# The last item's output and feed in three parts instead of two, with the order of the work laid anew

## The edit

The last item is cut in three parts: tiles 0 and 1, tile 2, and tile 3, with a third feed stream E. TensorE turns tile 2's output back ahead of tile 3's output matmuls, and each part's result is added to x and fed by itself. SyncE's order gains one unit; the orders of the other four engines and the whole bank sequence are replaced; three of the four K units are gone, and the one that is left stands near the end of TensorE's order. Of the orders only the last lines are shown, and the bank sequence is left out.

```diff
--- before.py
+++ after.py
@@ -41,7 +41,6 @@
 STRIP_STEPS = [[(g, c) for g in range(s, OG, 4) for c in GROUP_CHUNKS[g]] for s in range(4)]
 OUTPUT_STEPS = [steps[n] for n in range(max(len(steps) for steps in STRIP_STEPS)) for steps in STRIP_STEPS if n < len(steps)]
 OW = HD + 1
-TURNS = ((0, 1), (2, 3))
 RING = 4
 
 
@@ -57,13 +56,18 @@
 
 def parts(it):
 
-    return ((0, 1), (2, 3)) if it is CROSS[-1] else (tuple(range(TILES)),)
+    return ((0, 1), (2,), (3,)) if it is CROSS[-1] else (tuple(range(TILES)),)
+
+
+def turns(it):
+
+    return parts(it) if it is CROSS[-1] else ((0, 1), (2, 3))
 
 
 
 
 Feed = namedtuple("Feed", "item part tiles")
-FEED_STREAMS = {"Z": [Feed(it, 0, parts(it)[0]) for it in CROSS], "W": [Feed(CROSS[-1], 1, parts(CROSS[-1])[1])]}
+FEED_STREAMS = {"Z": [Feed(it, 0, parts(it)[0]) for it in CROSS], **{k: [Feed(CROSS[-1], n, parts(CROSS[-1])[n])] for n, k in ((1, "W"), (2, "E"))}}
 
 
 def cross_groups(it):
@@ -84,12 +88,16 @@
         yield from ([(("PT", t, n), 1)] for n in range(len(CHUNKS)))
         if t == TILES // 2:
             yield [(("OX", 0), 1)]
+        if t == TILES - 1 and len(parts(it)) > 1:
+            yield [(("OX", 1), 1)]
         yield [(("O", t), 1)]
         if t == TILES // 2 and len(parts(it)) > 1:
             yield [(("OT", 0), 1)]
     if len(parts(it)) > 1:
         yield [(("Y", 0), 1)]
-    yield [(("OX", 1), 1)]
+        yield [(("OT", 1), 1)]
+        yield [(("Y", 1), 1)]
+    yield [(("OX", len(turns(it)) - 1), 1)]
     yield [(("OT", len(parts(it)) - 1), 1)]
     yield [(("Y", len(parts(it)) - 1), 1)]
 
@@ -131,7 +139,7 @@
 
 
 Warm = namedtuple("Warm", "item index count")
-WARM = [Warm(CROSS[0], 0, 4)]
+WARM = [Warm(CROSS[0], 0, 1)]
 
 
 def warm_groups(w):
@@ -142,58 +150,59 @@
     "sync":
...
-        "Z4 L2 U4 L1 U5 L1 U19 L1 U4 L1 Z3 W1 Z1",
+        "Z4 L2 U4 L1 U5 L1 U19 L1 U4 L1 Z3 W1 Z1 E1",
     "gpsimd":
...
-        "P1 X1 Z1 U2 X2 Z2 F2 Z1 X1 F1 X1 Z1 X2 Z2 X1 Z1 X2 Z2 W2 Z1 W2 Z2",
+        "X1 U2 X2 Z2 F2 Z1 F1 X2 Z1 X2 Z2 X1 Z1 X2 Z2 W2 Z1 E1 Z1 W2 Z1 E3",
     "tensor":
...
-        "V1 Z1 V2 Z1 V1 Z1 V4 Z1 V1 X1 V1 X2 V1 X1 V1 X1 V3 X2 V3 Z1 V1 Z2 X1 Z1 X1 V1 Z1 V9 Z2 V1 Z2 V2 Z1 V2 W3 Z3 W2 "
-        "Z2 W1 Z1",
+        "Z1 V2 Z1 V2 Z1 X1 Z2 F1 V1 F7 Z1 V2 Z1 V1 Z1 V1 Z1 V4 Z1 V1 X1 V1 X4 V1 X1 V1 X1 V4 K1 V2 Z2 X1 V1 Z1 X1 Z2 V8 "
+        "Z1 V1 Z1 V2 Z2 V2 Z1 V3 W1 V2 W1 Z4 W1 Z1 E2 Z1 W1 E2",
     "scalar":
...
-        "X1 V1 X1 V3 X1 V1 Z1 V3 X1 Z4 V4 X1 V5 Z2 V1 Z2 V1 W2 Z1 W1 Z2 W2 Z2",
+        "V1 X1 V1 X1 V4 X1 Z1 V2 X1 V1 Z3 V1 Z1 V3 X1 V3 Z1 V2 Z3 V3 W1 Z1 W1 Z3 W1 E2 Z1 E1",
     "vector":
...
-        "Z1 F2 Z3 F1 X1 Z1 V2 X4 V1 X1 Z1 X1 Z1 X3 Z2 X1 Z2 X2 Z5 V1 Z3 V2 Z2 V1 W3 Z1 W1 Z1 W2 Z2 W1 Z2 W2 Z2 W1 Z1",
+        "U1 X4 V1 Z2 U1 Z1 F1 X2 Z2 X2 Z1 X1 Z2 X1 Z1 F1 Z2 F2 Z3 F1 X1 Z1 V2 X4 V1 X1 Z1 X1 Z1 X3 Z2 X1 Z1 X1 Z2 X1 Z4 "
+        "V1 Z3 V2 Z2 V1 W1 Z1 W1 V1 W1 Z1 W1 V1 E1 Z2 W1 Z1 W1 Z1 E1 Z1 W1 Z1 E5 W1 Z1 E1",
...
@@ -719,18 +728,18 @@
                     yield
 
                 def turn_back(pair):
-                    for t in TURNS[pair]:
+                    for t in turns(it)[pair]:
                         pe.wait_ge(*ps.drained(it, "O", t))
                     to = opens(it, "OX", pair)
-                    for n, t in enumerate(TURNS[pair]):
+                    for n, t in enumerate(turns(it)[pair]):
                         for region in range(2):
-                            last = tr(to[:, tile(2 * n + region)], o_raw[:, n, region], ident)
+                            last = tr(to[:, tile(2 * n + region)], o_raw[:, t % 2, region], ident)
                     last.then_inc(ps.fill(it, "OX", pair), 1)
 
                 def turn(part):
                     some = parts(it)[part]
-                    for pair in range(2):
-                        if TURNS[pair][0] in some:
+                    for pair, turned in enumerate(turns(it)):
+                        if turned[0] in some:
                             pe.wait_ge(*ps.drained(it, "OX", pair))
                     to = opens(it, "OT", part)
                     for t in some:
@@ -758,6 +767,9 @@
                         yield
                     if t == TILES // 2:
                         turn_back(0)
+                        yield
+                    elif t == TILES - 1 and len(parts(it)) > 1:
+                        turn_back(1)
                         yield
                     for n in range(len(CHUNKS)):
                         pe.wait_ge(*ps.drained(it, "PT", t, n))
@@ -778,7 +790,11 @@
                 if len(parts(it)) > 1:
                     finish(0)
                     yield
-                turn_back(1)
+                    turn(1)
+                    yield
+                    finish(1)
+                    yield
+                turn_back(len(turns(it)) - 1)
                 yield
                 turn(len(parts(it)) - 1)
                 yield
@@ -1032,6 +1048,9 @@
                     if t == TILES // 2 and len(parts(it)) > 1:
                         turned(0)
                         yield
+                if len(parts(it)) > 1:
+                    turned(1)
+                    yield
                 turned(len(parts(it)) - 1)
                 yield
 
@@ -1287,25 +1306,26 @@
                     v.tensor_tensor(values, of, own_key.rearrange("p (n h) -> p n h", h=HP).unsqueeze(3).to_broadcast([P, len(PAIRS), HP, HD]),
                                     ALU.mult).then_inc(ps.empty(it, "VF"), 1)
                     yield
-                for pair in range(2):
+                for pair, some in enumerate(turns(it)):
                     if it.index:
                         dve.wait_ge(*ps.full(before(it), "Y", len(parts(before(it))) - 1))
                     dve.wait_ge(*ps.full(it, "OX", pair))
-                    o = ps.bank(it, "OX", pair).rearrange("p (n w) -> p n w", w=32)[:, :, 0:HP * OW].rearrange("p n (h w) -> p n h w", w=OW)
+                    o = ps.bank(it, "OX", pair)[:, 0:len(some) * OG * 32].rearrange("p (n w) -> p n w", w=32)[:, :, 0:HP * OW].rearrange("p n (h w) -> p n h w", w=OW)
                     if pair:
-                        dve.wait_ge(*ps.drained(it, "OX", 0))
+                        dve.wait_ge(*ps.drained(it, "OX", pair - 1))
                     elif it.index:
                         dve.wait_ge(*ps.drained(before(it), "OX", 1))
-                    sums = inv_sum.rearrange("p t (n h) -> p (t n) h", h=HP)
+                    sums = inv_sum[:, 0:len(some)].rearrange("p t (n h) -> p (t n) h", h=HP)
                     step(v.reciprocal(sums, o[:, :, :, HD]))
-                    v.tensor_tensor(o_out[:, TURNS[pair][0]:TURNS[pair][1] + 1].rearrange("p t (n h d) -> p (t n) h d", h=HP, d=HD), o[:, :, :, 0:HD],
-                                    sums.unsqueeze(3).to_broadcast([P, 2 * OG, HP, HD]), ALU.mult).then_inc(ps.empty(it, "OX", pair), 1)
-                    yield
-                    if pair == 0 and len(parts(it)) > 1:
-                        finish(0)
-                        yield
-                finish(len(parts(it)) - 1)
-                yield
+                    v.tensor_tensor(o_out[:, some[0]:some[-1] + 1].rearrange("p t (n h d) -> p (t n) h d", h=HP, d=HD), o[:, :, :, 0:HD],
+                                    sums.unsqueeze(3).to_broadcast([P, len(some) * OG, HP, HD]), ALU.mult).then_inc(ps.empty(it, "OX", pair), 1)
+                    yield
+                    if len(parts(it)) > 1:
+                        finish(pair)
+                        yield
+                if len(parts(it)) == 1:
+                    finish(0)
+                    yield
 
             def feed_units(stream, feed):
                 it, part, some = feed
```

More of the change, by code:

```diff
@@ L144 @@
     "sync":
-        "Z4 L2 U4 L1 U5 L1 U19 L1 U4 L1 Z3 W1 Z1",
+        "Z4 L2 U4 L1 U5 L1 U19 L1 U4 L1 Z3 W1 Z1 E1",
     "gpsimd":
[4 rows of a table removed]
[4 rows of a table added]
     "tensor":
[13 rows of a table removed]
-    "scalar":
[11 rows of a table removed]
-    "vector":
[8 rows of a table removed]
[13 rows of a table added]
+    "scalar":
[11 rows of a table added]
+    "vector":
[9 rows of a table added]
 }
 BANK_TURNS = (
[L190 to L196, removed]
+    "012345670213456021345734560425160735142675301426753601420754121362103765421035476012437625407162405271524701524735246102"
+    "473651032467510524056270532701356214761437602543762534621503624173625410736042153607136547215436210547603254034760531056"
+    "324671034715346216527523415720346573250412654730264571062310425736104253602340240327514203765142075603217654317604320620"
+    "157436021436053710453271046531274012657340126527346015462573626017631270463521706240162701367213657265435713507520467523"
+    "467512306726501372460352137605476320653261473207312407632547632017254170654137265041307426150374261503742603714503104310"
```

(2 more changed lines are left out.)

## The computation

```python
x = x + _L0_xattn_ref(_layernorm(x), ctx, ctx, ...)        # stage A
x = x + _L0_ffn_ref(_layernorm(x), ...)                    # two layers of windowed attention and gated feed
x = x + _L1_xattn_ref(_layernorm(x), ctx, ctx, bias, w_out)   # stage C
x = x + _L1_ffn_ref(_layernorm(x), w1, b1, w2, b2)            # stage C, the feed

def _L1_ffn_ref(x, w1, b1, w2, b2):
    def act_quant(x):
        scale = 127.0 / jnp.clip(jnp.max(jnp.abs(x), axis=-1, keepdims=True), 1e-05)
        return jnp.clip(jnp.round(x * scale), -128.0, 127.0) / scale
    def bitlinear(x, w, b):                                # weight_quant: w rounded to -1, 0, 1 times a scale
        return jnp.einsum('bsd,fd->bsf', act_quant(rmsnorm(x)), weight_quant(w)) + b
    return bitlinear(gelu(bitlinear(x, w1, b1)), w2, b2)   # 128 -> 512 -> 128
```

## The kernel as it stood

| | before |
|---|---|
| median of 3 runs | 570.77 us (568.08 to 570.9) |
| profiled execution, its own time | 568.24 us |
| its span | 566.3 us |
| mean granted TensorE clock | 0.964 |
| TensorE matmul busy | 511.6 us (90%) |
| VectorE busy | 430.8 us (76%) |
| ScalarE busy | 442.7 us (78%) |
| GpSimd busy | 390.1 us (69%) |
| chain that ended last | PE 73%, ACT 15%, DVE 7%, issue 3% |

### One profiled run, no edit

One profiled execution on the slowest core, in us unless ns is written; L12 is line 12 of the kernel. 1 busy time (PEld: TensorE's weight loads), 2 busy tenths in 40 slices (PEclk: granted clock), 3 DMA queues, 4 the chain that ended last, 5 costly groups with the idle time before them and its releaser, 6 DMA issues.

```text
span 566.3 us, 15006 instructions
## 1 busy us (share of the span) xinstructions
PE 511.6 (90%) x5639; PEld 369.0 (65%) x5644; DVE 430.8 (76%) x1070; ACT 442.7 (78%) x1174; POOL 390.1 (69%) x239
## 2 busy tenths in 40 slices
PE   6979999999999999999999999999999997877722
PEld 4557576786678677677667758757866784644602
DVE  3879999878786675774746888666886889788787
ACT  3366787989978899988699898798789967935823
POOL 2001579898999989988879899999869265324221
PEclk9999999999999999999999999999999999986955
DMA  8900011001100210200110200020002000000000
GB/s 295 423 8 10 16 38 27 22 3 39 29 2 2 52 47 2 66 2 2 32 37 1 67 1 3 20 59 22 3 19 60 21 21 2 1 19 1 2 19 20
DMA packets 12952, 21.47 MB, mean 38 GB/s; under 512 B 1488, under 2 KB 7504, under 8 KB 12752
## 3 DMA queue, kind: packets, MB, share of 16 engines
q1 hardware_dynamic: 12448, 20.25, 12.0%
q10 hardware_dynamic: 432, 0.25, 0.2%
HBM read 12.11 MB, written 1.05 MB: 23 GB/s over the span
## 4 chain that ended last, share of the span: by engine, by line
PE 73%; ACT 15%; DVE 7%; issue 3%; POOL 1%; DMA 1%; ACTq 0%; DVEq 0%; POOLq 0%
PE ps L843 10%; PE ps L937 6%; PE ps L901 6%; PE ps L912 5%; PE ps L756 5%; PE ps L890 5%; PE ps L771 5%; PE ps L704 5%; PE ps L871 4%; PE ps L856 4%; PE ps L883 4%; PE ps L944 3%; PE ps L716 2%; ACT probsT L1022 2%; PE ps L865 2%
## 5 line engine op out<-in xcount | busy, mean ns | idle before, releaser
L626 POOL TENSOR_TENSOR inv_norm<-guarded,minus_half 128x16 f32<-128x16 f32 x32 | 93.2, 2913 | 4.2 <-DVE guarded L1400 4.2
L1089 ACT ACTIVATE probs_l<-ps,neg_max_l 128x128 f32<-128x128 f32 x256 | 90.7, 389 | 6.2 <-DVE neg_max_l L1407 6.0
L630 POOL TENSOR_TENSOR rot_a<-rot_a,rot_b 128x1024 f32<-128x1024 f32 x32 | 75.7, 2364 | 0.0
L642 POOL TENSOR_TENSOR probs_l<-probs_l,row_sum_l 128x1024 f32<-128x1024 f32 x32 | 60.6, 1896 | 19.7 <-DVE row_sum_l L1415 19.6
L843 PE MATMUL ps<-w_qkv,hT_l 128*128 128x512 f32 x128 | 65.5, 606 | 0.0
L1391 DVE TENSOR_TENSOR rot_a<-ps,rot 128x512 f32<-128x512 f32 x64 | 43.8, 685 | 28.4 <-ACT squares L1072 27.4
L635 POOL TENSOR_TENSOR rot_a<-rot_a,inv_norm 128x1024 f32<-128x1024 f32 x32 | 60.9, 1902 | 2.2
L1089 ACT ACTIVATION_READ_ACCUMULATOR probs_l<-ps,neg_max_l 128x1 f32 x256 | 58.6, 229 | 0.0
L1407 DVE TENSOR_REDUCE neg_max_l<-ps 128x4 f32<-128x512 f32 x64 | 42.1, 683 | 21.0 <-PE ps L871 20.8
L1022 ACT ACTIVATE probsT<-ps 128x512 f32<-128x512 f32 (+1 forms) x96 | 46.7, 539 | 14.5 <-PE ps L756 14.3
L756 PE MATMUL ps<-ident,probs 128*128 128x128 f32 x320 | 49.4, 295 | 8.5 <-ACT probs L1003 8.5
(11 more groups left out here) (162 smaller groups left out, 1249.6 us busy)
## 6 DMA issues: line engine op xcount, KB each, us to landing
v_win<-v_win SPq DMA_DIRECT2D x56, 128.0 KB, 2.3
bias_t<-score_bias SPq DMA_DIRECT2D x1, 2464.0 KB, 17.0
layer_w<-layer SPq DMA_DIRECT2D x2, 900.0 KB, 10.7
w_qkv<-wqkv SPq DMA_DIRECT2D x2, 768.0 KB, 9.9
v_flat<-value_tables SPq DMA_DIRECT2D x4, 272.0 KB, 3.0
x_res<-x SPq DMA_DIRECT2D x4, 256.0 KB, 7.5
probs_l<-rot SPq DMA_DIRECT2D x1, 768.0 KB, 7.5
out<-x_res SPq DMA_DIRECT2D x3, 256.0 KB, 2.2
```

What stands on the lines that cost most here:

```text
L626: g.tensor_tensor(inv_norm[:, t], guarded[:, t], minus_half, ALU.pow).then_inc(norms_inverted.sem, 1)
L630: g.tensor_tensor(rot_a[:, t], rot_a[:, t], rot_b[:, t % 2], ALU.add).then_inc(rot_added.sem, 1)
L642: g.tensor_tensor(w, w, row_sum_l[:, t].unsqueeze(2).to_broadcast([P, LH, P]), ALU.mult).then_inc(probs_ready.sem, 1)
L1089: last = a(probs_l[:, t % 2, tile(hd)], ps.bank(it, "S", t, half)[:, tile(c)], ACT.Exp, bias=neg_max_l[:, t, hd:hd + 1], accum_out=row_sum ...
```

## A guess before measuring

TensorE bounds most of the span, a VectorE-led latency chain the tail. Gains of 2.1 and up to 2.7 us less 3.0 us added give about 1.8 us off 570.8: 569.0, taken as 569.2 us; range 564.5 to 574.0 us.

## Timing with the edit

Slower: a run takes 0.99% more time than it did.

| | before | after |
|---|---|---|
| median | 569.57 us (568.08 to 570.9, 4 runs) | 574.65 us (573.99 to 575.11, 4 runs) |
| ratio, 95% interval | | 1.0099 (1.0069 to 1.0129) |
| profiled execution, its own time | 568.24 us | 574.4 us |
| its span | 566.3 us | 572.6 us |
| mean granted clock | 0.964 | 0.956 |

The kernel became about 1% slower.

The account below looks back on a forecast made before the run.

Parts of the forecast that it names:

- What bounds the kernel: TensorE, 90% busy or more, bounds most of the span; in the tail a latency chain led by VectorE does.
- The small steps added, 3.0 us: Tail, VectorE: a third part repeats about fifteen small steps of 0.2 us, some 3 us, not shrinking with the tiles.
- The last chain shorter by 2.1 us: Last part, one tile instead of two: a Gelu, a Square, half the scaling and half the final step less, about 2.1 us.
- Up to 2.7 us of work moved into idle time: Tail: tile 2 is turned, projected and started before tile 3 is through, in VectorE's 2.7 us idle ahead of 535.7 us.
- The other side, 574 us: Tile 2's feed delays tile 3's output on VectorE some 3 us, middle loses 2 us; slower by over 0.5%: chance 0.23.
- Nothing from the rest of the order: Before the tail, the new order and bank sequence only shuffle small waits: 0 on average, some 3 us either way.
- The starting point: The kernel before, taken at 570.8 us, from which the forecast subtracted 1.8 us.

## Afterwards

### Why the prediction was wrong

The main cause of the loss is the third part's own small steps on VectorE, some 3.1 us of the 3.9 us that the end of the kernel became longer. The last item's output and feed were cut into three parts instead of two, and every part brings its own statistics, scales and step sizes. Most of them work on one, two or four numbers per partition, and their price hardly depends on how many tiles they serve. With three parts VectorE did 21 instructions (17 of them of this kind) and 3.0 us more between the last exponential and the last multiply-add, and that stretch grew from 34.4 to 38.3 us. Put back to two parts with all else as changed, the kernel took 569.53 us, no different from the kernel before (ratio 1.0009), and the stretch 34.4 us. With two parts and 17 small steps merely done twice it took 573.10 us. Counted from the first part's residual sum, behind which all doubled steps stand, to the end, it needed 31.44 us where two parts alone need 28.34 us and three parts 32.21 us. So 3.1 us go with the added steps, and 0.8 us are left, nearly all of them further waits. The forecast set 3.0 us of such steps against two gains, 2.1 and up to 2.7 us, and expected 1.8 us less; neither gain came.

**What bounds the kernel.** The forecast said: TensorE through most of the span, VectorE in a latency chain in the tail. This held. In the tail, from the last exponential on, VectorE was busy 27.0 of 34.4 us, ScalarE 15.4 and TensorE 13.4.

**The small steps added, 3.0 us.** The forecast took fifteen steps of 0.2 us. The sum came out right, 3.02 us of busy time in the trace, but with luck: there were 21 instructions, at 0.14 us each. It was taken to be one entry among others that outweigh it; it is most of the loss.

**The last chain shorter by 2.1 us.** This is the step that failed first. It counted a Gelu, a Square, half a scaling and half a final step as gone because the last part has one tile instead of two. They were not gone, they had moved to the middle part, on the same engines and in the same tail. The last part's chain is what ends last only if it can start when its tile is ready, and it could not, since VectorE was taken by the parts ahead of it: tile 3's sum was added 18.1 us behind the last exponential instead of 9.7 us, at 550.0 us, and the normalisation of its feed waited until 555.4 us. What counts is VectorE's whole work in the stretch and the waits between, and both grew with the split.

**Up to 2.7 us of work moved into idle time.** This failed too. The idle stretch ahead of the first part's sum was 2.68 us before and 2.89 us after. TensorE's order places the first part's projection ahead of tile 2's own way through it, so nothing of tile 2's feed was ready. Tile 2's output had been turned back early enough:

```profile
534.84 0.38 PE L736 MATMUL ps<-ident,o_raw 128*128 128x128 f32 x2
...
538.35 0.25 DVE L1319 RECIPROCAL inv_sum<-ps 128x16 f32<-128x16 f32 x1
```

But VectorE's own order keeps its division and multiplication (0.5 us) behind the first part's sum, so even these did not go into the idle stretch; an order that lets them was not tried. Over the tail VectorE's idle time went from 7.35 to 8.24 us. In the six further kernels it was between 7.6 and 8.6 us, however the parts were ordered. The likely reason is that each step waits for the one ahead of it or for a trip through another engine, and one more step on VectorE delays the next trip.

**The other side, 574 us.** The forecast named it as tile 2's feed standing ahead of tile 3's output on VectorE (3 us), with a slower middle (2 us). The time came true by luck: tile 3's output did stand behind in the trace, by 8.4 us and not 3 us, but it isn't the cause. With tile 3's output moved ahead, its sum came 4.6 us earlier and the kernel took 574.45 us, the same. With all three parts taken in turn it took 573.46 us, 1.2 us less. So the order of the parts, as far as it was tried, is worth about 1 us, and the added steps some 3 us.

**Nothing from the rest of the order.** This held within what can be measured: with two parts in the new order the ratio was 1.0009 (0.9988 to 1.0030). The forecast did not look at the K units (matmuls whose results nobody reads), of which three were taken away and one moved. With four of them back at the start the three-part kernel took 572.25 us, 2.4 us less than without, and the two-part form 569.02 us, 0.5 us less, which is inside the intervals. Of the 2.4 us, 1.95 us are in the traces ahead of the tail, and 1.3 us of these come at one place: a fall of TensorE's granted clock at 472 us, where 34 matmuls took 2.34 us instead of 1.26 us, was in one profiled execution and not in the other. The Trainium skill (TensorE: Matmul & The Clock Gate, Part 1: The HAM clock gate) states the two levels, 1.2 and 2.4 GHz; the factor of 1.86 between these durations is near the 2 between the levels.

**The starting point.** The forecast counted down from 570.8 us, the median of three executions of the kernel before. With a fourth it is 569.57 us, so 1.2 us of the forecast's level came from there.

**What stays open.** The medians of three and two parts differ by 5.1 us, the tails by 3.9 us. Where the 0.8 us of the tail come from that the added steps don't explain was not tried. The other 1.2 us of the medians must lie ahead of the tail. The two profiled executions are level there (531.94 and 532.04 us), but the two-part form's was about 1.1 us longer than eight of its ten and at a lower mean clock (0.946 against 0.961 to 0.967). The fall of the clock at 472 us stands in two of the four profiled executions with three parts and in none of the four with two. Whether the split has any part in when the clock falls was not tried, nor what sets it off.

### What to carry to other kernels

Before a tail is cut into more parts, count on its fullest engine the instructions whose price does not shrink with the part: here the third part brought 21 more instructions, 3.0 us of VectorE time, and the end of the kernel became 3.9 us longer. A part made smaller shortens the end only if its chain can start at once; where an in-order engine is busy 27 of 34 us, what a part sheds goes to another part on the same engine, and its idle rest need not take up added work: 17 added steps of 3.0 us together made the stretch 3.1 us longer, though VectorE was idle 4.6 us in it. Doubling the suspected steps in the old form is a cheap test that needs no new order.

### What the runs showed of the hardware

A VectorE step on a column takes 0.15 to 0.18 us, almost the same for one, two or four numbers per partition (a reciprocal of the scales 0.16, 0.17 and 0.18 us), and a dependent one starts about 0.2 us after the one ahead of it. These are rows of such a chain on one number, from the changed kernel's tail:

```profile
566.03 0.16 DVE L1194 TENSOR_TENSOR d_scale<-greatest,root_Z 128x1 f32<-128x1 f32 x1 [0.66 <-POOL root_Z L594]
566.23 0.15 DVE L1195 TENSOR_SCALAR d_scale<-d_scale 128x1 f32<-128x1 f32 x1
566.42 0.17 DVE L1196 RECIPROCAL d_scale<-d_scale 128x1 f32<-128x1 f32 x1
566.62 0.15 DVE L1197 TENSOR_SCALAR d_scale<-d_scale 128x1 f32<-128x1 f32 x1
```

The Trainium skill (VectorE: DVE Perf Modes, The TRN2 errata — SBUF-src ops pay a fixed extra latency per instruction) says that a large tile pays the latency once and many small ones pay it each; the trace agrees, with 0.15 us for a step on one number per partition and 0.55 us for one on 512.

The recorded clock can't be trusted at the start. In the changed kernel the group of 34 attention matmuls that began at 25.62 us took 2.34 us, and the next one 1.25 us, yet the record says 1.00 for both; in the two-part form with K units the same group took 2.34 us as well and the record says 0.50. The windows, the changed kernel's first:

```profile
20.00:25.00 5.00, 5.00 (x19) 2.99 (x16) 4.76 (x14) 2.28 (x5) 0.00 (x0) 1.00 1.08 455
25.00:30.00 5.00, 4.92 (x52) 3.11 (x48) 3.52 (x9) 2.70 (x6) 0.00 (x0) 1.00 0.61 256
```

```profile
20.00:25.00 5.00, 5.00 (x20) 3.42 (x20) 4.02 (x12) 1.66 (x4) 0.00 (x0) 0.50 1.05 443
25.00:30.00 5.00, 5.00 (x48) 3.73 (x44) 2.73 (x7) 2.04 (x4) 0.00 (x0) 0.50 0.66 275
```

The durations of like matmuls tell the pace; the Trainium skill (TensorE: Matmul & The Clock Gate, Seeing it yourself) warns of the trace's clock events on this chip too.
